# Causal attention on one core: the triangle of the diagonal score tiles is cleared by GpSimd after the exponential, not added by TensorE before it

**Profile.** One profiled execution on the slowest core, in us unless ns is written; L12 is line 12 of the kernel. 1 busy time (PEld: TensorE's weight loads), 2 busy tenths in 40 slices (PEclk: granted clock), 3 DMA queues, 4 the chain that ended last, 5 costly groups with the idle time before them and its releaser, 6 DMA issues. The chain is left out here.

```text
span 8008.3 us, 93210 instructions
## 1 busy us (share of the span) xinstructions
PE 6521.5 (81%) x25353; PEld 3056.9 (38%) x25353; DVE 5126.3 (64%) x6712; ACT 3401.2 (42%) x5974; POOL 4264.0 (53%) x2638
## 2 busy tenths in 40 slices
PE   7899988986877758788887878878788787489997
PEld 3444444434455522222222223223223222356665
DVE  6666666645611129889798897989989899511113
ACT  1344444442000026666565665656656565111111
POOL 4212222200022229888798887978979799133333
PEclk8999999997777778888888888879889888689999
DMA  4223332204143333333343342333334333222224
GB/s 88 56 53 65 65 66 59 58 21 129 37 105 86 99 84 87 86 96 93 73 99 81 98 104 71 89 84 97 97 80 107 77 86 75 90 66 58 48 58 108
DMA packets 416601, 636.80 MB, mean 80 GB/s; under 512 B 62534, under 2 KB 227718, under 8 KB 413766
## 3 DMA queue, kind: packets, MB, share of 16 engines
q1 hardware_dynamic: 377110, 569.68, 28.5%
q0 software_dynamic: 38960, 60.97, 4.1%
HBM read 489.85 MB, written 147.10 MB: 80 GB/s over the span
## 5 line engine op out<-in xcount | busy, mean ns | idle before, releaser
L1550 POOL TENSOR_TENSOR ss_h<-ss_h,ss_C 128x1024 f32<-128x1024 f32 x1024 | 2388.9, 2361 | 380.4 <-DVE ss_h L1733 231.9
L1604 ACT ACTIVATE ss_ps_e<-ss_dtr,ss_A 128x512 f32<-128x512 f32 x2048 | 1391.8, 688 | 1175.5 <-DVE ss_h L1733 1076.9
L1733 DVE TENSOR_TENSOR_SCAN ss_h<-ss_ps_e,ss_hs,ss_h 128x512 f32<-128x512 f32 x1024 | 1235.8, 1263 | 42.1 <-ACT ss_ps_e L1604 42.1
L1733 DVE TENSOR_TENSOR_SCAN ss_h<-ss_ps_e,ss_h 128x512 f32<-128x512 f32 x1024 | 1172.7, 1202 | 18.8 <-ACT ss_ps_e L1604 18.8
L403 ACT ACTIVATE at_pt<-at_psT 128x512 f32<-128x512 f32 (+3 forms) x1536 | 711.8, 490 | 1060.4 <-PE at_psT L575 797.2
L1801 PE MATMUL ss_ps_y<-ss_h,ss_sel 128*32 128x512 f32 x4096 | 1067.5, 670 | 47.1 <-POOL ss_h L1550 47.0
L1718 DVE TENSOR_TENSOR ss_h<-ss_ps_r,ss_B 128x2048 f32<-128x2048 f32 x384 | 872.2, 2271 | 358.6 <-PE ss_ps_r L1787 242.1
L457 DVE TENSOR_REDUCE at_mx<-at_ring 128x1 f32<-128x512 f32 (+3 forms) x1536 | 783.5, 551 | 212.8 <-PE at_ring L548 130.6
L1787 PE MATMUL ss_ps_r<-ss_dtu,ss_rep 128*128 128x512 f32 x768 | 489.2, 723 | 496.4 <-DVE ss_h L1718 310.2
L1558 POOL TENSOR_TENSOR ss_h<-ss_dur,ss_B 128x1024 f32<-128x1024 f32 x256 | 599.1, 2365 | 32.3 <-PE ss_ps_y L1801 19.8
L1801 PEld LDWEIGHTS ss_ps_y<-ss_h,ss_sel 128*32 128x32 f32 x4096 | 237.2, 122 | 905.8 <-issue 727.2
(11 more groups left out here) (240 smaller groups left out, 9425.4 us busy)
## 6 DMA issues: line engine op xcount, KB each, us to landing
ss_dtr<-ss_scr_dt SPq DMA_DIRECT2D x512, 256.0 KB, 4.8
ss_B<-ss_scr SPq DMA_DIRECT2D x128, 256.0 KB, 5.1
ss_scr_dt<-ss_upad SPq DMA_DIRECT2D x128, 256.0 KB, 2.0
ss_dur<-ss_scr_du SPq DMA_DIRECT2D x512, 64.0 KB
ss_C<-ss_scr SPq DMA_DIRECT2D x256, 128.0 KB, 5.9
at_scr<-at_parts SPq DMA_DIRECT2D x32, 768.0 KB, 3.9
at_Qs<-at_scr SPq DMA_DIRECT2D x192, 128.0 KB, 4.7
at_Ks<-at_scr SPq DMA_DIRECT2D x192, 128.0 KB, 7.2
```

The costliest lines, as they stand in the source:

```text
L1550: nc.gpsimd.tensor_tensor(x, x, C4[:, 2 * half:2 * half + 2], ALU.mult).then_inc(S["g_ok"], 1)
L1604: nc.scalar.activation(ps_e[:, m % E], dtr[:, k % 2, G % GB], ACT.Exp, scale=A[:, d, G, n:n + 1]).then_inc(S["exp_ok"], 1)
L1733: nc.vector.tensor_tensor_scan(x, ps_e[:, m % E], x, hs[:, G, n:n + 1] if s % CH else 0.0, ALU.mult, ALU.add).then_inc(S["h_ok"], 1)
```

**Starting point.**

| | before |
|---|---|
| time, median of 3 | 7984.45 us (7981.56 to 7990.22) |
| profiled execution | 8010.1 us, its span 8008.3 us |
| 150 to 1800 us (most of attention) | TensorE busy 1481.13 us of 1650, VectorE 1027.39, ScalarE 699.08, GpSimd 342.12 |
| granted TensorE clock in that stretch | 0.93 |
| mask matmuls on transposed scores (line 575) | 1024, from 123.8 to 1773.7 us |

**Reference program.**

```python
q = rope((x @ W_q).reshape(b, t, 16, 16).transpose(0, 2, 1, 3))
k = rope((lat @ W_uk) ...)                 # lat = layernorm(x @ W_dkv)
scores = jnp.einsum('bhqd,bhkd->bhqk', q, k) / jnp.sqrt(16.)
scores = jnp.where(jnp.tril(ones(t, t)), scores, -jnp.inf)
attn = jax.nn.softmax(scores, axis=-1)
out = jnp.einsum('bhqk,bhkd->bhqd', attn, v)
```

**Change tried.** TensorE no longer adds the triangle to the transposed scores, and its copy of that mask is gone; the mask of the "score" steps stays. After the exponentials of the fourth head of a diagonal tile GpSimd clears the triangle in the first 128 columns of all four heads at once, in place, with one `affine_select`, and signals `masked`; the "pv" of a diagonal tile waits for `masked`, not for the exponentials. GpSimd's new step stands at the place of the tile's fourth "st" in its list of steps, and GpSimd waits there until the exponentials and then its own clearing are done.

```diff
                 def emit(op, b, u, c, slot, bank):      # GpSimd
                     kind = op[0]
-                    if kind == "latstat":
+                    if kind == "st" and op[4] == 3 and DIAGONAL[OWN.index(op) // 4]:
+                        o = OWN.index(op)
+                        alone(pool, exp_done, UO * u + o + 1)
+                        p = pt[:, o // 4 % PTB, :, 0:P]
+                        nc.gpsimd.affine_select(p, p, [[0, 4], [1, P]], ALU.is_ge, 0.0, base=0, channel_multiplier=-1
+                                                ).then_inc(masked, 1)
+                        alone(pool, masked, UM * u + sum(DIAGONAL[:o // 4 + 1]))
+                    elif kind == "latstat":
...
                     elif kind == "st":                  # TensorE
-                        last = nc.tensor.matmul(psT[:, bank, 0:hi - lo], Ks[0:KM, c, 4 * g + h, P * j:P * j + P],
-                                                Qs[0:KM, c, 4 * g + h, lo:hi], start=True, stop=not diagonal)
-                        if diagonal:
-                            last = nc.tensor.matmul(psT[:, bank, 0:P], identb[:, :], maskk[:, :], start=False, stop=True)
-                        last.then_inc(st_full, 1)
+                        nc.tensor.matmul(psT[:, bank, 0:hi - lo], Ks[0:KM, c, 4 * g + h, P * j:P * j + P],
+                                         Qs[0:KM, c, 4 * g + h, lo:hi], start=True, stop=True).then_inc(st_full, 1)
                     elif kind == "pv":
-                        pe.wait_ge(exp_done, 4 * m + 4)
+                        if DIAGONAL[op[1]]:
+                            pe.wait_ge(masked, UM * u + sum(DIAGONAL[:op[1] + 1]))
+                        else:
+                            pe.wait_ge(exp_done, 4 * m + 4)
```

More of the change, by code:

```diff
@@ L98, in attention @@
         ident, identb = sb("ident", [P, P]), sb("identb", [P, P], BF16)
-        maskq, maskk = sb("maskq", [P, P], BF16), sb("maskk", [P, P], BF16)
+        maskq = sb("maskq", [P, P], BF16)
         sel = sb("sel", [P, P])
@@ L105, in attention @@
         ta, tb = sb("ta", [P, 2, HALF]), sb("tb", [P, 2, HALF])
-        masks = ta[:, 0, 0:2 * P].rearrange("p (m n) -> p m n", m=2)
+        masks = ta[:, 0, 0:P]
         tf, tr = sb("tf", [P, HALF]), sb("tr", [P, HALF])
@@ L135, in attention @@
         pool_s = sem("at_pool_s")
+        masked = sem("at_masked")
         scr = nc.dram_tensor("at_scr", [2, P, 3, T], BF16, kind="Internal").ap()
@@ L143, in attention @@
         EVAC = 40
+        DIAGONAL = [j >= 4 * hf for g, hf, j in TILES]
+        UM = sum(DIAGONAL)
         def queries(hf, j):
@@ L252, in _ @@
                                  (bet, io["lat_b"]), (cosT, io["cosT"]), (sinT, io["sinT"]), (ident, io["ident"]),
-                                 (sel, io["sel"]), (masks, io["masks"])):
+                                 (sel, io["sel"]), (masks, io["mask_q"])):
                     sp.dma_start(dst[:, :], src).then_inc(loaded, 16)
@@ L411, in _ @@
                 nc.vector.tensor_copy(identb[:, :], ident[:, :]).then_inc(cast_ok, 1)
-                nc.vector.tensor_copy(maskq[:, :], masks[:, 0]).then_inc(cast_ok, 1)
-                nc.vector.tensor_copy(maskk[:, :], masks[:, 1]).then_inc(cast_ok, 1)
-                dve.wait_ge(cast_ok, 3)
+                nc.vector.tensor_copy(maskq[:, :], masks[:, :]).then_inc(cast_ok, 1)
+                dve.wait_ge(cast_ok, 2)
                 dve.wait_ge(const_ok, 4)
@@ L504, in _ @@
                 pe.wait_ge(const_ok, 4)
-                pe.wait_ge(cast_ok, 3)
+                pe.wait_ge(cast_ok, 2)
                 pe.wait_ge(loaded, 16 * LOADS)
@@ L567, in emit @@
                         n, bank = UO * u + o, o % STB
-                        lo, hi, diagonal = queries(hf, j)
+                        lo, hi, _ = queries(hf, j)
                         if (hf, j, h) == (0, 0, 0):
@@ L2329, in host_constants @@
         "cosT": cosT, "sinT": sinT, "ident": ident,
-        "masks": np.stack([above, above.T], 1) * np.float32(NEG),
+        "mask_q": above * np.float32(NEG),
         "iota_cap": np.tile(np.arange(CAP, dtype=np.float32), (NE, 1)),
```

**Predicted.** TensorE was taken to set attention's pace, busy 1481 of 1650 us. Losses of about 94 us against a gain of 50, partly overlapping existing waits, left a net loss of 30 us: 8012 us forecast, between 7962 and 8060 us.

**Outcome.** Run time went up by 1.8%.

| | before | after |
|---|---|---|
| time, median | 7987.24 us (7981.56 to 7990.22) | 8114.46 us (8099.19 to 8119.11) |
| ratio | | 1.0182, 95% interval 1.0147 to 1.0217 |
| last exponential of attention | 1774.0 us | 1890.8 us |

The kernel became slower by 127 us. The first exponential starts at 124 us in both traces and the last one 116.8 us later after the change, so the loss lies in attention. Each kernel has one trace. The median of a kernel's times less the end of attention in its trace is 6203 to 6226 us in the six kernels that ran several times, so an end of attention is good to some 10 us either way (an estimate).

What follows compares the result with a forecast made beforehand.

Steps and rivals of the forecast that it cites:

- TensorE's removed matmuls are worth 50 us: Attention on TensorE: 1024 mask matmuls at 0.06 us free about 61 us, counted as 50 since ScalarE shares the limit on 512-wide tiles.
- the clearing hides in quiet stretches, and not where GpSimd has other work first: GpSimd's list in attention: "pv" comes a tile later, hiding the pass, except behind other work; losses about 94 us.
- 49 us beside the rotary items: Three masks queue behind three rotary items: about 5 us per second-half unit, 2 us per first-half unit, over 7 batches.
- 45 us at maxT and the unit ends: TensorE waits about 2.5 us at the ends of 15 units, 37 us; maxT in mid-unit may add 8 us.
- the waits, cut for their overlap with others, are the whole price: Attention's sum: losses about 94 us, gain 50; stalls partly overlap with existing waits, so a net loss of 30 us.
- the forecast had 0.9 us: GpSimd's added pass over 512 elements per lane, per diagonal tile: estimated 0.9 us, plus 0.3 us for signals.

**Why the forecast had the direction right and the size wrong.**

The main cause of the loss is the place of the clearing in GpSimd's list of steps, behind the rotary items (sums and splits for a later unit) and maxT (the score maxima of the next unit). The values wait there for the clearing, and TensorE pays for these waits twice, in idle time and in a lower clock. With the clearings kept and only those steps put behind them, attention ended 104.3 us earlier (1786.5 against 1890.8 us); with the clearing left out altogether it ended 139.5 us earlier (1751.3 us). The forecast was 28 us slower, 8012 us, at most 8060 (its net of 30 us on the 7984 us before makes 8014); the kernel took 8114 us.

- **That TensorE's removed matmuls are worth 50 us.** Mis-sized. With the mask matmuls gone and no clearing at all, attention ended 22.7 us earlier than before (1751.3 against 1774.0 us). A mask matmul did add 0.06 us to the next start, but TensorE's busy time fell by 40.0 us and not by 61, and 17.3 us came back as idle time. TensorE was also at the lower clock for 259 us of that stretch and not for 225, in one trace of each kernel.
- **That the clearing hides in quiet stretches, and not where GpSimd has other work first.** Right in kind. TensorE waited 80.8 us in total for it (94 us had been forecast); values that start behind a rotary item or a maxT start 0.05 us after the clearing's end. With the order changed these waits were 24.5 us.
- **How the waits divide: 49 us beside the rotary items, 45 us at maxT and the unit ends.** Too much for the first, near for the second. With the rotary items put behind the clearing the waits fell by 31.5 us to 49.3 us. In time that change gave back 75.8 us, more than twice the waits, and putting maxT behind it as well 28.5 us. The 35.2 us that the reordered kernel still took over the one without a clearing are 25.6 us of busy time and 9.6 us of idle time of TensorE; why its clock stayed lower, 0.91 against 0.92, is open.
- **That the waits, cut for their overlap with others, are the whole price, so that 94 less 50 us comes down to a net of 30.** This is the step that failed. The overlap itself held: 80.8 us of waits stand beside 57.0 us more of idle time, the changed kernel against the one without a clearing. But the sum had no term for TensorE's clock, and that was the largest: with the same matmuls TensorE was busy for 82.5 us more (1507.57 against 1425.06 us), at a granted clock of 0.87 against 0.92. By an estimate the clock can be the whole of it. By the traces' records TensorE was busy at the lower level for 404 us in the changed kernel and for 226 us without the clearing. At that level a mask matmul holds up the next one by 0.11 us and not by 0.06, so about half of these 178 us is lost: 89 us.

So a list of waits on the engine that sets the pace has a second price, and it had to be a term of the sum: here 82.5 us of busy time, more than the 57.0 us of idle time themselves.

That the clock fell for the pauses is seen in three ways. In the changed kernel's trace it falls to the lower level 46 times from 150 us to the end of attention, and 24 times before the change and 25 times without the clearing. Of the 46 falls 29 come in a pause of over 1 us ahead of the values or within 2 us of its end; there are 35 such pauses, and none in the other two kernels. With the same matmuls and the same clearings, and only the order on GpSimd changed, the time at the lower level went from 447 to 304 us. And 960 matmuls of zeros ahead of the waiting values brought attention's end from 1890.8 to 1842.0 us, the time at the lower level from 447 to 249 us and the granted clock from 0.87 to 0.93. A part of this last gain is the extra matmuls as such: in the reordered kernel, where few pauses are left, they took the lower level from 304 to 232 us, but attention ended 19.1 us later. With the mask matmuls put back beside the clearing, attention took until 1912.0 us at 0.89, so it was not the thinner list of TensorE that lowered the clock most.

The Trainium skill says in "TensorE: Matmul & The Clock Gate", section "Part 1: The HAM clock gate", that the default state is the throttled one, and "activity releases the throttle". The traces here agree, by 0.87 with the pauses and 0.93 with the pauses filled, means of the two levels of 1.2 and 2.4 GHz.

**What to carry to other kernels.**

Before moving work to an engine that looks half idle, read what stands ahead of the new step in that engine's own order, not its busy share: GpSimd was busy for a fifth of the stretch, and 104 us of the loss were order alone. Where TensorE sets the pace, price a new pause twice: its length, and the lower clock for the matmuls around it, which is read from the busy time of the same matmuls at either granted clock. And a removed matmul need not give back its distance to the next start: here 61 us by that count, 22.7 us in the end.

**What was not expected of the hardware.**

- GpSimd's `affine_select` over 512 float32 elements per lane took 0.637 us, as long as a one-input pass of that size (0.62 us) and about half of a two-input pass (1.16 us); the forecast had 0.9 us.
- Useless matmuls made the changed kernel faster: 960 of them, ahead of values that had to wait, took 48.8 us off attention.
- A pause of 2.03 us ahead of the values, up to 1187.73 us, went with 13.7 us at the lower clock (1186.8 to 1200.5 us), in which TensorE was busy for 12.77 us.
- With 1024 matmuls taken away the granted clock was 0.92 and not 0.93, in one trace of each kernel; that the removal did it is not shown.
